# First attention: maxima products from 32-row tiles, four heads at once, and rings of four and two banks

## The chip, the cores and the metric

The kernel runs on one core of one Trainium2 chip. The metric is the device time of one execution in microseconds; the median of several runs is compared. Engines are named as in the profile: PE is TensorE (PEld its weight loads), DVE is VectorE, ACT is ScalarE, POOL is GpSimd, and SP is the engine whose queue issues most DMAs.

## What is computed

The kernel computes two layers over 8 sequences of 512 tokens with 128 features. The change touches the first attention only:

```python
B, S, DIM, HEADS, HEAD_DIM = 8, 512, 128, 16, 8
xn = layernorm(x)
q, k, v = split(xn @ w_qkv)                 # each [8, 16, 512, 8]
scores = einsum('bhqd,bhkd->bhqk', q, k) * HEAD_DIM ** -0.5
attn = softmax(scores)
x = x + (attn @ v) @ w_proj + b_proj + ffn0(xn)   # ffn0: 12 experts mixed by top-3 weights, two layers
x = x + second_layer(layernorm(x))          # a second attention and routed experts
```

A softmax wants the maximum of each row of scores, so that the exponentials stay in range. Any number near the maximum will do, since it cancels in the division.

## The kernel before

The program has three stages, one block of engine programs each. `prepare_and_mix` (L116) normalises the input, makes q, k and v and mixes the 12 experts. `attend` (L781) is the first attention. `second_layer` does the rest. The tiles shared by the first two are made in `build`.

**Stacks.** q and k are kept as sums of three bf16 parts (`PARTS`), so that bf16 products reach fp32 accuracy. The first stage writes the parts to DRAM (`qk_parts`, SP at L257), three stores for q and three for k in each block of one sequence. `gather_stacks` (L95) then loads them as stacks of 72 rows (9 pairs of parts by 8 features) plus 2 rows: `ks` and `qs`, double-buffered over sequences (`par`), 13 DMAs (`LOADS`) for 8 heads, an octet.

**Two kinds of product.** For each of 128 queries of a head (a unit; 4 per head, 32 per octet, 16 octets) PE makes:
- the maxima product (`score`): queries by keys into a score bank, of which DVE takes the row maximum (`maxima`, L905);
- the shifted product (`shifted`): keys by queries into another bank, with the maximum subtracted through the 2 extra rows, of which ACT takes the exponential (`exponentiate`, L985).

Then `values` multiplies the probabilities of four heads by v and a column of ones, each head in a 32-column tile of the array, fp32.

**Order of the work.** An octet is 8 steps (`STEPS`) of four units (`QUAD`). It is written out by hand. In step s PE runs, for j = 0 to 3, one maxima product of three steps later (`LEAD`, which reaches into the next octet) and one shifted product of this step; after j = 1 come the values products of the step before. At fixed steps it also has transposes: of the kept products (after steps 1 and 6), of the attention (2), the projection (3), and of the maxima (5). DVE takes the four maxima of a step in pairs, with `normalize` after the first pair of steps 2 and 7, `add_input` in step 4 of every second octet, and `split_maxima` after step 4. ACT takes the four exponentials, with copies of the accumulated products in steps 0 and 4, of the attention in 3 and of the maxima in 6. The last octet, and the last three steps of the one before, have no maxima products. SP issues `gather_stacks` of the sequence after and sends the split maxima to the stack rows (`put_maxima`, L848).

**Banks.** PSUM has 8 banks: before the change a ring of three for the maxima products, a ring of three for the shifted products, one for the values and one for the rest (`misc`). `slot` gives the bank and `readers` how many readings must be done; PE waits for it before each product (`s_free`, `exp_done`).

**At the seam.** The first 20 maxima products (`EARLY`) are made in the last part of the first stage, one at a time between expert products (`first_scores`, `first_maximum`, L439), in two banks. `attend` starts with the remaining 12 of the first octet and 12 of the second, before any shifted product.

## Time and profile before

| | us |
|---|---|
| median of 3 runs | 1090.89 |
| the runs | 1089.68, 1090.89, 1090.93 |
| the profiled execution | 1089.2 |
| its span, first to last instruction | 1087.5 |

| engine | busy us in the span | share |
|---|---|---|
| PE | 898.4 | 83% |
| PEld | 513.5 | 47% |
| DVE | 832.4 | 77% |
| ACT | 674.2 | 62% |
| POOL | 416.0 | 38% |

The first stage ends near 278 us, the first attention runs from there to about 707 us, and the second layer takes the rest. Busy shares are means over all three stages; a PE that is busy in the records is not PE at its peak, since products overlap and a record outlasts the time to the next one. The mean granted clock of TensorE was 0.922 of 2.4 GHz, with 0.5 meaning 1.2 GHz.

### The profile page before, as it was taken

Reading aid. Unit: us, or ns where it says so; the run is one execution under the profiler, and the core shown is the slowest. Engines: PE = TensorE matmul, PEld = TensorE weight load, DVE = VectorE, ACT = ScalarE, POOL = GpSimd, SP = SyncE. Lnnn points to the kernel's source line nnn. Section 1 sums busy time; section 2 is a strip of 40 time slices with the busy share of each in tenths; the row PEclk is TensorE's granted clock in tenths of the full one; section 3 lists DMA queues with packets and bytes.
Section 4 is the critical chain, followed back from the end, with each engine's and each line's share of the span. In section 5 each row is a group of like instructions: output and inputs, shape, how many; then the busy total and the mean of one; then the engine's idle time right before and its main releaser. Section 6 shows DMA issues by size and latency. Waiting matters only on the chain. (4 is left out here: it accounts for less than half of the span.)

```text
span 1087.5 us, 16646 instructions
## 1 busy us (share of the span) xinstructions
PE 898.4 (83%) x4904; PEld 513.5 (47%) x4904; DVE 832.4 (77%) x1880; ACT 674.2 (62%) x1472; POOL 416.0 (38%) x349
## 2 busy tenths in 40 slices
PE   3899999998899999999999999769898888881112
PEld 1577777775223333333333333247667866771001
DVE  5667666677878888887888887259689837968987
ACT  4788777875267777776777777656335765773120
POOL 4487877876240000000000000000577708854881
PEclk9799999999689999999999999979998999996555
DMA  4333331150612323222222220000013532541222
GB/s 147 74 74 74 74 74 30 48 103 1 196 34 42 63 41 55 46 46 46 45 45 45 45 47 2 1 19 2 27 47 109 145 88 35 121 82 35 29 31 82
DMA packets 80465, 63.78 MB, mean 59 GB/s; under 512 B 8114, under 2 KB 76800, under 8 KB 80128
## 3 DMA queue, kind: packets, MB, share of 16 engines
q1 hardware_dynamic: 69120, 54.39, 22.4%
q0 software_dynamic: 11264, 8.43, 4.4%
q8 instruction: 37, 0.61, 0.2%
q14 instruction: 44, 0.36, 0.1%
HBM read 37.74 MB, written 24.46 MB: 57 GB/s over the span
## 5 line engine op out<-in xcount | busy, mean ns | idle before, releaser
L905 DVE TENSOR_REDUCE mx<-banks 128x1 f32<-128x512 f32 x492 | 311.1, 684 | 57.2 <-PE banks L1026 56.0
L985 ACT ACTIVATE probs<-banks 128x512 f32<-128x512 f32 x512 | 274.0, 602 | 121.1 <-PE banks L1026 121.0
L1026 PE MATMUL banks<-ks,qs 74*128 74x512 bf16 x492 | 195.1, 399 | 2.2 <-DVE identb L895 1.4
L1026 PE MATMUL banks<-qs,ks 74*128 74x512 bf16 x512 | 194.1, 386 | 2.6 <-ACT probs L985 2.4
L1026 PE MATMUL banks<-probs,vw 128*32 128x512 f32 x1024 | 138.5, 613 | 14.3 <-ACT oT L991 12.6
L1403 POOL DMA_INDIRECT x_all<-ys,index x64 | 121.6, 1899 | 71.4 <-DMA ys<-yg 49.0
L541 ACT ACTIVATE w<-banks,C 128x128 f32<-128x128 f32 x384 | 109.6, 374 | 50.8 <-PE banks L621 50.0
L1026 PEld LDWEIGHTS banks<-ks,qs 74*128 74x128 bf16 x492 | 48.3, 98 | 156.0 <-DVE mx L905 118.1
L875 POOL COPY vw<-v_all 128x512 f32<-128x512 f32 (+1 forms) x8 | 4.9, 611 | 293.6 <-PE banks L1026 292.2
L1390 POOL DMA_INDIRECT xs<-rows,index x64 | 74.0, 1156 | 83.7 <-DVE gate_hi L1517 64.9
L314 POOL TENSOR_TENSOR w<-w 128x512 f32<-128x512 f32 x64 | 82.0, 1280 | 51.6 <-ACT w L541 45.5
L1921 PE MATMUL banks<-w,hid 128*128 (+1 forms) x616 | 76.9, 279 | 15.4 <-ACT hid L1791 15.3
L1921 PEld LDWEIGHTS banks<-w,hid 128*128 128x128 f32 x616 | 72.4, 193 | 24.6 <-issue 23.7
L1026 PEld LDWEIGHTS banks<-qs,ks 74*128 74x128 bf16 x512 | 49.9, 99 | 51.6 <-ACT probs L985 11.3
L2066 PE MATMUL banks<-ident,rows 128*128 128x128 f32 x32 | 6.9, 356 | 75.6 <-DVE rows L1578 75.6
L404 DVE TENSOR_TENSOR w<-banks,C 128x512 f32<-128x512 f32 x64 | 43.9, 686 | 19.1 <-PE banks L621 18.9
L417 DVE SCALAR_TENSOR_TENSOR x_all<-banks,C,x_all 128x128 f32<-128x128 f32 x128 | 44.8, 350 | 16.9 <-PE banks L621 13.5
L1026 PEld LDWEIGHTS banks<-probs,vw 128*32 128x32 f32 x1024 | 20.5, 108 | 68.9 <-ACT probs L985 36.0
L621 PE MATMUL banks<-W_high,hT_high 128*128 128x512 f32 x96 | 45.6, 475 | 8.0 <-DVE hT_low L434 5.9
L1921 PE MATMUL banks<-w,xgT 128*128 x180 | 45.4, 396 | 5.4 <-issue 3.6
L295 POOL TENSOR_TENSOR w<-w 128x256 f32<-128x256 f32 x64 | 46.9, 732 | 5.0
L621 PE MATMUL banks<-W_high,x_high 128*128 128x512 f32 x96 | 46.9, 489 | 0.0
(240 smaller groups left out, 1681.5 us busy)
## 6 DMA issues: line engine op xcount, KB each, us to landing
ks<-qk_parts SPq DMA_DIRECT2D x48, 192.0 KB
qs<-qk_parts SPq DMA_DIRECT2D x144, 64.0 KB
qk_parts<-split SPq DMA_DIRECT2D x48, 128.0 KB, 2.4
xs<-zrow SPq DMA_DIRECT2D x10, 580.5 KB, 7.6
xg<-xs SPq DMA_DIRECT2D x22, 258.0 KB, 3.4
ys<-yg SPq DMA_DIRECT2D x22, 256.0 KB, 2.4
w<-in_w SPq DMA_DIRECT2D x2, 2048.0 KB, 12.6
x_all<-in_x SPq DMA_DIRECT2D x8, 256.0 KB, 6.5
```

Of the source, the lines that this page charges most:

```text
L295: pool.tensor_tensor(to[i % 2], a[:, 0:2 * P], a[:, 2 * P:4 * P], ALU.add).then_inc(done, 1)
L314: pool.tensor_tensor(a[0], a[0], a[1], ALU.add).then_inc(summed, 1)
L404: v.tensor_tensor(part[g % JOBS_HELD][:, k * GW:(k + 1) * GW].rearrange("p (e d) -> p e d", d=P), e_bank[n % RING].rearrange("p (e d) -> p ...
L417: ins = v.scalar_tensor_tensor(x, e_bank[n % RING][:, e * P:(e + 1) * P], c[:, e:e + 1], x, ALU.mult, ALU.add)
L541: last = act.activation(part[g % JOBS_HELD][:, k * GW + e * P:k * GW + (e + 1) * P], e_bank[n % RING][:, e * P:(e + 1) * P], ACT.Copy, sca ...
L621: return nc.tensor.matmul(out, lhsT, rhs, start=start, stop=stop)
L905: v.tensor_reduce(mx[:, o, u:u + 1], s_bank[slot(par, o, u)], AX.X, ALU.max).then_inc(s_free, 1)
L985: act.activation(probs[:, s % 2, j, :], e_bank[slot(par, o, s * QUAD + j)], ACT.Exp, scale=SCALE).then_inc(exp_done, 1)
L1026: return nc.tensor.matmul(out, lhsT, rhs, start=start, stop=stop)
L1390: pool.indirect_dma_start(xs[h][:, :], bass.IndirectOffsetOnAxis(index[:, h, c, k:k + 1], 0), rows[:, h * HTILE + k, :], None).then_inc(sc ...
L1403: pool.indirect_dma_start(x_all[:, i * P:(i + 1) * P], None, ys[h][:, :], bass.IndirectOffsetOnAxis(index[:, h, c, k:k + 1], 0), compute_o ...
L1921: return nc.tensor.matmul(o, lhsT, rhs, start=start, stop=stop)
```

## The change

- A new DRAM tensor `leading` and a new tile `lead` hold, for each head, 32 rows: the two leading bf16 parts of q and k in their four pairs (2 x 2 x 8 features). Four heads fill 128 rows. The first stage writes it with four more stores for q and four for k in each block, so SP issues 14 instead of 6. `gather_leading` loads it, two DMAs for an octet.
- The maxima product of head j of four reads rows 32j to 32j + 31 of `ql` and `kl`; it no longer reads the 74-row stack. Its maximum is therefore that of a product of the leading parts. The units of a group of four are four heads at the same queries; so are those of `first_scores`, which still goes one at a time. The maxima are written at a permuted column.
- The maxima products get a ring of four banks, and PE issues all four of a step together after one wait, for the reading of all four of the step before. The shifted products get a ring of two. A step on PE is then: four maxima products, shifted products 0 and 1, values, shifted products 2 and 3.
- The wait for the stacks moves from the first maxima product to the first shifted product of an octet.
- `split`, `xa` and `C3T` move into tiles that are not yet in use (`lead` and `qs`).

```diff
@@ -40,6 +40,10 @@
 
 OCT = 8
 LOADS = PARTS * PARTS + PARTS + 1
+QUAD = 4
+TERMS = 4
+RG = P // QUAD
+LEADS = 2
 EARLY = 20
 ROWS = PARTS * PARTS * HD
 
@@ -110,6 +114,15 @@
                          qk_parts[bass.ds(b, 1), 0, heads, a].rearrange("a h d n -> (a d) h n")).then_inc(s, 16)
 
     sp.dma_start(qs[ROWS:ROWS + 2, par, heads, :], m["zero"][:, None, :].broadcast_to([2, OCT, NTOK])).then_inc(s, 16)
+
+
+def gather_leading(sp, m, b, par, o):
+
+    s = m["lead_loaded"][par][o]
+    quads = slice(o * OCT // QUAD, (o + 1) * OCT // QUAD)
+    for x, t in enumerate((m["ql"], m["kl"])):
+        rows = m["leading"][b, x, quads] if isinstance(b, int) else m["leading"][bass.ds(b, 1), x, quads].rearrange("a q p n -> (a q) p n")
+        sp.dma_start(t[:, par, quads, :], rows.rearrange("q p n -> p q n")).then_inc(s, 16)
 
 
 def prepare_and_mix(nc, ctx, m):
@@ -149,8 +162,9 @@
     ve, sd, r0, nt_, rstd = (sb(n, [P, NTILE]) for n in ("ve", "sd", "r0", "nt_", "rstd"))
     shift = sb("shift", [P, NTILE])
     x_high, x_low = sb("x_high", [P, 2, NTOK], F32R), sb("x_low", [P, 2, NTOK], F32R)
-    split = sb("split", [P, 2, PARTS, NTOK], BF16)
-    xa = sb("xa", [DA, NTOK])
+    split = m["lead"][:, :, 1, 0:PARTS, :]
+    spare = m["qs"][:, 1, :, :].bitcast(F32).rearrange("p h n -> p (h n)")
+    xa, C3T = spare[0:DA, 0:NTOK], spare[0:L + 1, NTOK:2 * NTOK]
     Z = sb("Z", [P, NT * NR, L])
     Zr = sb("Zr", [P, NT * NR, L])
     mx = sb("mx", [P, NT * NR, 8])
@@ -159,7 +173,6 @@
     Mk = sb("Mk", [P, NT * NR, L])
     Sm = sb("Sm", [P, NT * NR])
     C = sb("C", [P, 3, NT * NR, L])
-    C3T = sb("C3T", [L + 1, NTOK])
 
     banks = ctx.enter_context(nc.psum_tensor("banks0", [P, 8, NTOK], F32))
     prep_bank = [banks[:, 0, :], banks[:, 1, :]]
@@ -183,7 +196,7 @@
     rstd_ready = sem("rstd_ready")
     h_bank_t, h_bank_g, h_bank_x = h_bank[:, 0:P], h_bank[:, P:2 * P], h_bank[:, 2 * P:3 * P]
     NPROJ = 3
-    STORES = 16 * 2 * PARTS
+    STORES = 16 * 2 * (PARTS + TERMS)
 
     JOBS = []
     for i in range(NTILE + LAG):
@@ -255,6 +268,11 @@
                     sp.wait_ge(parts_ready, 2 * b + 1 + w)
                     for c in range(PARTS):
                         sp.dma_start(qk_parts[b, w, :, c], split[:, w, c, :]).then_inc(parts_stored, 16)
+                    for c in range(2):
+                        for k in range(2):
+                            at = (2 * c + k if w == 0 else 2 * k + c) * HD
+                            to = m["leading"][b, w].rearrange("q (j r) n -> (q j) r n", j=QUAD)[:, at:at + HD, :]
+                            sp.dma_start(to, split[:, w, c, :]).then_inc(parts_stored, 16)
                 if b == 0:
                     sp.wait_ge(stacks_clear, 1)
                 if b < BLOCKS // 9:
@@ -265,8 +283,10 @@
                     for par in range(2):
                         sp.dma_start(m["ks"][ROWS:ROWS + 2, par, :, :], m["one"][:, None, :].broadcast_to([2, H, NTOK])).then_inc(ones_put, 16)
                     sp.wait_ge(parts_stored, STORES)
+                    gather_leading(sp, m, 0, 0, 0)
                     for o in range(2):
                         gather_stacks(sp, m, 0, 0, o)
+                    gather_leading(sp, m, 0, 0, 1)
             sp.wait_ge(parts_stored, STORES * NB)
             sp.wait_ge(ones_put, 32)
             sp.wait_ge(rows_clear, 16 * 2 * (BLOCKS // 9))
@@ -436,7 +456,8 @@
             def first_maximum(u):
 
                 v.wait_ge(m["s_full"], u + 1)
-                v.tensor_reduce(m["mx"][:, 0, u:u + 1], prep_bank[u % 2], AX.X, ALU.max).then_inc(m["s_free"], 1)
+                at = (u // (QUAD * NT) * QUAD + u % QUAD) * NT + u // QUAD % NT
+                v.tensor_reduce(m["mx"][:, 0, at:at + 1], prep_bank[u % 2], AX.X, ALU.max).then_inc(m["s_free"], 1)
 
             def prepare(b, s):
                 if s == 4:
@@ -707,14 +728,14 @@
             def first_scores(u):
 
                 if u == 0:
-                    pe.wait_ge(m["stack_loaded"][0][0], 16 * LOADS)
-                    pe.wait_ge(ones_put, 32)
+                    pe.wait_ge(m["lead_loaded"][0][0], 16 * LEADS)
                 if u < 2:
                     pe.wait_ge(bank_free[u], 4 * NB)
                 else:
                     pe.wait_ge(m["s_free"], u - 1)
-                h, t = u // NT, u % NT
-                mm(prep_bank[u % 2], m["qs"][0:ROWS + 2, 0, h, t * P:(t + 1) * P], m["ks"][0:ROWS + 2, 0, h, :]).then_inc(m["s_full"], 1)
+                quad, t, j = u // (QUAD * NT), u // QUAD % NT, u % QUAD
+                g = slice(j * RG, (j + 1) * RG)
+                mm(prep_bank[u % 2], m["ql"][g, 0, quad, t * P:(t + 1) * P], m["kl"][g, 0, quad, :]).then_inc(m["s_full"], 1)
 
             def prepare(b, s):
                 if s == 1:
@@ -774,13 +795,11 @@
     sb = lambda n, s, d=F32: ctx.enter_context(nc.sbuf_tensor(n, s, d))
     sem = lambda n: ctx.enter_context(nc.semaphore(n))
     x_all, v_all, ident = m["x_all"], m["v_all"], m["ident"]
-    qk_parts = m["qk_parts"]
-    QUAD = 4
     UNITS = OCT * NT
     STEPS = UNITS // QUAD
     LEAD = 3
 
-    qs, ks, vw, zero, one = m["qs"], m["ks"], m["vw"], m["zero"], m["one"]
+    qs, ks, ql, kl, vw = m["qs"], m["ks"], m["ql"], m["kl"], m["vw"]
     wproj = sb("wproj", [P, P])
     identb = sb("identb1", [P, P], BF16)
     probs = sb("probs", [P, 2, QUAD, NTOK])
@@ -793,13 +812,13 @@
     attT = sb("attT", [P, NTOK])
 
     banks = ctx.enter_context(nc.psum_tensor("banks1", [P, 8, NTOK], F32))
-    RING = 3
-    e_bank = [banks[:, i, :] for i in range(RING)]
-    s_bank = [banks[:, RING + i, :] for i in range(RING)]
+    E_RING, S_RING = 2, 4
+    e_bank = [banks[:, i, :] for i in range(E_RING)]
+    s_bank = [banks[:, E_RING + i, :] for i in range(S_RING)]
     o_bank, misc = banks[:, 6, :], banks[:, 7, :]
 
     w_loaded, w1_loaded, w2_loaded, filled = sem("w_loaded1"), sem("w1_loaded"), sem("w2_loaded"), sem("filled1")
-    stack_loaded = m["stack_loaded"]
+    stack_loaded, lead_loaded = m["stack_loaded"], m["lead_loaded"]
     m_loaded = [sem("m_loaded0"), sem("m_loaded1")]
     v_ready, moments = sem("v_ready"), sem("moments")
     s_full, s_free = m["s_full"], m["s_free"]
@@ -816,16 +835,13 @@
         if not isinstance(value, int) or value > 0:
             eng.wait_ge(s, value)
 
-    def slot(par, o, u):
-
-
-        return ((2 * par + o) * UNITS + u) % RING
-
-    def readers(par, o, b, u):
-
-        at = (2 * par + o) * UNITS + u
-        back = RING if at >= RING else at + 4 * UNITS - max(i for i in range(4 * UNITS) if i % RING == at % RING)
-        return (2 * b + o) * UNITS + (u - back + 1)
+    def slot(ring, par, o, u):
+
+        return ((2 * par + o) * UNITS + u) % ring
+
+    def readers(ring, b, o, u):
+
+        return (2 * b + o) * UNITS + u - ring + 1
 
     def rounds(eng, first, octet, last):
 
@@ -860,6 +876,7 @@
                 if more2:
 
                     ge(sp, e_full, 2 * UNITS * b)
+                    gather_leading(sp, m, b + 1, 1 - pb, o)
                     gather_stacks(sp, m, b + 1, 1 - pb, o)
                 if more1:
                     put_maxima(b + o, (pb + o) % 2, 1 - o)
@@ -902,7 +919,8 @@
                     v.wait_ge(s_full, n + 1)
                     if u == 0:
                         ge(v, m_split, 2 * b + o - 1)
-                    v.tensor_reduce(mx[:, o, u:u + 1], s_bank[slot(par, o, u)], AX.X, ALU.max).then_inc(s_free, 1)
+                    at = (s // NT * QUAD + j) * NT + s % NT
+                    v.tensor_reduce(mx[:, o, at:at + 1], s_bank[slot(S_RING, par, o, u)], AX.X, ALU.max).then_inc(s_free, 1)
 
             def split_maxima(b, o):
 
@@ -982,7 +1000,7 @@
                     act.wait_ge(e_full, g * QUAD + j + 1)
                     if j == 0:
                         ge(act, av_done, g - 1)
-                    act.activation(probs[:, s % 2, j, :], e_bank[slot(par, o, s * QUAD + j)], ACT.Exp, scale=SCALE).then_inc(exp_done, 1)
+                    act.activation(probs[:, s % 2, j, :], e_bank[slot(E_RING, par, o, s * QUAD + j)], ACT.Exp, scale=SCALE).then_inc(exp_done, 1)
 
             def keep_products(b, quad):
                 g = QUAD * b + quad
@@ -1025,26 +1043,31 @@
             def mm(out, lhsT, rhs, start=True, stop=True):
                 return nc.tensor.matmul(out, lhsT, rhs, start=start, stop=stop)
 
+            def loads(n, b, par):
+
+                return 16 * n * (b // 2 + 1) if isinstance(b, int) else 8 * n * (b - par + 2)
+
             def score(b, par, o, s, js=range(QUAD)):
 
                 if s == 0 and js[0] == 0:
-                    pe.wait_ge(stack_loaded[par][o], 16 * LOADS * (b // 2 + 1) if isinstance(b, int) else 8 * LOADS * (b - par + 2))
+                    pe.wait_ge(lead_loaded[par][o], loads(LEADS, b, par))
+                quad, t = o * OCT // QUAD + s // NT, s % NT
+                ge(pe, s_free, readers(S_RING, b, o, s * QUAD + js[-1]))
                 for j in js:
                     u = s * QUAD + j
-                    h, t = o * OCT + u // NT, u % NT
-                    ge(pe, s_free, readers(par, o, b, u))
-                    mm(s_bank[slot(par, o, u)], qs[0:ROWS + 2, par, h, t * P:(t + 1) * P], ks[0:ROWS + 2, par, h, :]).then_inc(s_full, 1)
+                    g = slice(j * RG, (j + 1) * RG)
+                    mm(s_bank[slot(S_RING, par, o, u)], ql[g, par, quad, t * P:(t + 1) * P], kl[g, par, quad, :]).then_inc(s_full, 1)
 
             def shifted(b, par, o, s, js):
 
                 if s == 0 and js[0] == 0:
+                    pe.wait_ge(stack_loaded[par][o], loads(LOADS, b, par))
                     pe.wait_ge(m_loaded[o], 16 * (b + 1))
                 t = s % NT
                 for j in js:
                     h = o * OCT + s // NT * QUAD + j
-                    if j != 2:
-                        ge(pe, exp_done, readers(par, o, b, s * QUAD + j))
-                    mm(e_bank[slot(par, o, s * QUAD + j)], ks[0:ROWS + 2, par, h, t * P:(t + 1) * P], qs[0:ROWS + 2, par, h, :]).then_inc(e_full, 1)
+                    ge(pe, exp_done, readers(E_RING, b, o, s * QUAD + j))
+                    mm(e_bank[slot(E_RING, par, o, s * QUAD + j)], ks[0:ROWS + 2, par, h, t * P:(t + 1) * P], qs[0:ROWS + 2, par, h, :]).then_inc(e_full, 1)
 
             def values(b, par, o, s):
 
@@ -1102,15 +1125,15 @@
                 begin = isinstance(b, int) and b == 0 and o == 0
                 n = 2 * b + o
                 for s in range(STEPS):
-                    for j in range(QUAD):
-                        if s < STEPS - LEAD:
-                            if more1:
-                                score(b + o, (pb + o) % 2, 1 - o, s + LEAD, [j])
-                        elif more2:
-                            score(b + 1, 1 - pb, o, s + LEAD - STEPS, [j])
-                        shifted(b, pb, o, s, [j])
-
-                        if j == 1:
+                    if s < STEPS - LEAD:
+                        if more1:
+                            score(b + o, (pb + o) % 2, 1 - o, s + LEAD)
+                    elif more2:
+                        score(b + 1, 1 - pb, o, s + LEAD - STEPS)
+                    for js in ((0, 1), (2, 3)):
+                        shifted(b, pb, o, s, js)
+
+                        if js[0] == 0:
                             if s > 0:
                                 values(b, pb, o, s - 1)
                             elif not begin:
@@ -2173,8 +2196,12 @@
             m["vw"] = sb1("vw", [P, 2, NT, H, VW])
             m["zrow"] = sb1("zrow", [P, XW])
             m["qk_parts"] = nc.dram_tensor("qk_parts", [NB, 2, H, PARTS, HD, NTOK], BF16, kind="Internal").ap()
+            m["leading"] = nc.dram_tensor("leading", [NB, 2, H // QUAD, P, NTOK], BF16, kind="Internal").ap()
             m["mx"] = sb1("mx1", [P, 2, OCT * NT])
             m["s_full"], m["s_free"] = (first.enter_context(nc.semaphore(n)) for n in ("s_full", "s_free"))
+            m["lead"] = sb1("lead", [P, 2, 2, H // QUAD, NTOK], BF16)
+            m["ql"], m["kl"] = m["lead"][:, 0, :, :, :], m["lead"][:, 1, :, :, :]
+            m["lead_loaded"] = [[first.enter_context(nc.semaphore(f"lead_loaded{p}{o}")) for o in range(2)] for p in range(2)]
             m["stack_loaded"] = [[first.enter_context(nc.semaphore(f"stack_loaded{p}{o}")) for o in range(2)] for p in range(2)]
             with ExitStack() as c:
                 prepare_and_mix(nc, c, m)
```

## Rows read from the trace of the kernel before

**Rows 1.** The page, part 1: busy us, share of the span and instructions

```profile
PE 898.4 (83%) x4904; PEld 513.5 (47%) x4904; DVE 832.4 (77%) x1880; ACT 674.2 (62%) x1472; POOL 416.0 (38%) x349
```

**Rows 2.** Stretches: length, busy us by engine, granted clock, DMA share, GB/s

```profile
400.00:420.00 20.00, 19.09 (x118) 7.19 (x115) 16.70 (x29) 14.31 (x28) 0.61 (x1) 1.00 0.35 53
...
680.00:700.00 20.00, 17.08 (x102) 4.31 (x94) 5.54 (x45) 16.02 (x32) 0.00 (x0) 1.00 0.00 1
```

**Rows 3.** The page, part 5: groups; busy, mean ns, idle time before

```profile
L905 DVE TENSOR_REDUCE mx<-banks 128x1 f32<-128x512 f32 x492 | 311.1, 684 | 57.2 <-PE banks L1026 56.0
L985 ACT ACTIVATE probs<-banks 128x512 f32<-128x512 f32 x512 | 274.0, 602 | 121.1 <-PE banks L1026 121.0
...
L1026 PE MATMUL banks<-probs,vw 128*32 128x512 f32 x1024 | 138.5, 613 | 14.3 <-ACT oT L991 12.6
```

**Rows 4.** Order of time, a plain step: start, us, engine, line, idle before

```profile
434.50 1.07 PE L1026 MATMUL banks<-probs,vw 128*32 128x512 f32 x8
435.49 0.39 PE L1026 MATMUL banks<-ks,qs 74*128 74x512 bf16 x1
...
435.92 2.48 DVE L905 TENSOR_REDUCE mx<-banks 128x1 f32<-128x512 f32 x4 [0.34 <-PE banks L1026]
...
436.14 2.06 ACT L985 ACTIVATE probs<-banks 128x512 f32<-128x512 f32 x4 [0.76 <-PE banks L1026]
...
437.02 0.38 PE L1026 MATMUL banks<-qs,ks 74*128 74x512 bf16 x1
437.32 1.06 PE L1026 MATMUL banks<-probs,vw 128*32 128x512 f32 x8
```

**Rows 5.** Order of time: a weight load that waits for a reduction

```profile
310.38 2.48 DVE L905 TENSOR_REDUCE mx<-banks 128x1 f32<-128x512 f32 x4 [0.51 <-PE banks L1026]
...
311.12 0.10 PEld L1026 LDWEIGHTS banks<-ks,qs 74*128 74x128 bf16 x1 [0.20 <-DVE mx L905]
```

**Rows 6.** Order of time: a step without maxima products

```profile
685.15 1.06 PE L1026 MATMUL banks<-probs,vw 128*32 128x512 f32 x8
...
686.58 2.07 ACT L985 ACTIVATE probs<-banks 128x512 f32<-128x512 f32 x4 [0.50 <-PE banks L1026]
...
687.72 1.07 PE L1026 MATMUL banks<-probs,vw 128*32 128x512 f32 x8
```

**Rows 7.** Order of time on POOL: the copy once per block, six idle times

```profile
450.94 0.61 POOL L875 COPY vw<-v_all 128x512 f32 x1 [49.95 <-PE banks L1026]
...
555.12 0.61 POOL L875 COPY vw<-v_all 128x512 f32 x1 [52.72 <-PE banks L1026]
```

**Rows 8.** Order of time: further work of a block

```profile
430.27 0.60 PE L1066 MATMUL banks<-ident,oT 128*128 128x128 f32 x4
...
432.33 0.25 DVE L922 RECIPROCAL rden<-banks 128x16 f32<-128x16 f32 x1
432.62 0.29 DVE L926 TENSOR_TENSOR att<-banks,rden 128x128 f32<-128x128 f32 x1
...
666.73 1.06 PE L1026 MATMUL banks<-wproj,attT 128*128 128x128 f32 x8
...
669.24 0.68 DVE L932 TENSOR_TENSOR x_all<-banks,x_all 128x512 f32<-128x512 f32 x1
```

**Rows 9.** Order of time: the start of the attention

```profile
279.54 7.27 DVE L905 TENSOR_REDUCE mx<-banks 128x1 f32<-128x512 f32 x12 [0.49 <-PE banks L1026]
...
301.27 0.10 PEld L1026 LDWEIGHTS banks<-ks,qs 74*128 74x128 bf16 x1 [1.66 <-issue]
...
301.93 0.69 DVE L905 TENSOR_REDUCE mx<-banks 128x1 f32<-128x512 f32 x1 [2.14 <-PE banks L1026]
```

**Rows 10.** Stretches of 4 us with a lower granted clock

```profile
304.00:308.00 4.00, 4.00 (x16) 0.74 (x14) 1.70 (x4) 1.45 (x3) 4.00 (x5) 0.55 0.00 0
...
504.00:508.00 4.00, 3.32 (x14) 0.85 (x14) 1.73 (x4) 2.42 (x5) 0.00 (x0) 0.70 0.68 96
```

**Rows 11.** Order of time on SP: the last block's stores

```profile
233.47 7.27 SPq L257 DMA_DIRECT2D qk_parts<-split  x6
```

## The prediction

> **What bounds the kernel now.** I read the page's busy shares first, then the stretches, then the costliest groups, and last the order of time in one step. TensorE (PE) is busy 83% of the span and VectorE (DVE) 77% [rows 1]. That is a mean over three stages, and the change works in the middle one, the first attention, so I look there. Between 400 and 420 us PE is busy 19.1 of 20 us at full clock, DVE 16.7 and ScalarE (ACT) 14.3 [rows 2]. The groups say what fills them: a reduction that takes a row maximum is 684 ns, an exponential 602 ns, and there are 512 of each in 128 steps of four (492 reductions are on record) [rows 3].
>
> One plain step, from one start of the values products to the next, is 437.32 - 434.50 = 2.82 us [rows 4]. In it PE gives 0.99 us to the values products (434.50 to 435.49), then seven intervals between eight 512-column products (435.49 to 437.02, 1.53 us, 0.22 each), and 0.30 from the last product to the values products, 0.09 more than a plain interval (rounded). 0.99 + 1.53 + 0.30 = 2.82: PE is without a gap, so a plain step is bound by PE. The four reductions take 2.48 us together and wait 0.34 us; the four exponentials 2.06 us and wait 0.76. So the reader is to see that DVE has only a third of a microsecond of slack per step. Anything that takes more than that from DVE, or makes it wait, becomes the new bound.
>
> **The handoff that decides.** The old ring of three score banks lets PE refill a bank while DVE reads the next. The new ring of four is refilled as one group: `score` waits once, for the reductions of all four products of the step before, and only then issues four. So in every step DVE has nothing to read from its last reduction until the next first product is there. Two rows price this. From reduction to PE: the reductions of 310.38 start one by one, the first ends 0.68 later at 311.06, and the weight load that waited for it starts at 311.12, so 0.06 us [rows 5]. From PE to reduction: a product started at 435.49 is read at 435.92, 0.43 us [rows 4]. The new DVE cycle is 2.48 + 0.06 + 0.43 = **2.97 us**, against 2.82. I take these two values as they stand, since the wait that replaces them is the same wait; a 32-row product could deliver sooner, which is the fast rival below.
>
> **Part by part.**
> (a) Score products in 32-row tiles. Before: 4 x 0.22 = 0.87 us of PE per step. After, lower bound 0.22 (the four run wholly beside each other), upper bound 0.87 (they don't). The nearest row is the values products, four heads in four 32-column tiles: eight records in 0.99 us [rows 4] where one 613 ns each in series would be 4.9 [rows 3]; they do run beside each other. I take 0.36 for row tiles, with an entry into and an exit from the tile shape of 0.10 each, as the 0.09 at the entry of the values products shows. PE per step is then 0.36 + 0.20 + 0.87 + 0.09 + 0.99 = 2.51 (bounds 2.2 and 3.0), so PE is freed by about 0.3 us, but it sits under DVE's 2.97.
> The Trainium skill (TensorE: Matmul & The Clock Gate, section Packing small matmuls) gives 3.07x for four row tiles of 512 columns. By that the group would be 0.28, and as PE isn't the bound the sum would fall by less than 1 us; no row here shows row tiles.
> The Trainium skill (TensorEngine Tiling, section Key Properties) says that changing the tiling mode drains the array, which speaks against alternating shapes in every step. Read as a whole drain on either side, the 0.10 would be nearer the 0.16 by which a product's record of 0.38 [rows 4] outlasts its interval of 0.22, and the sum would rise by some 4 us; the 0.09 at the values products speaks for less than a whole drain.
>
> (b) Shifted products in a ring of two. Here a product waits for the exponential two before it. The chain is: values start, +0.99 third shifted product, +0.43 exponential, +0.49 the next (2.06 less 0.60, by three, [rows 4]), +0.60 its end, +0.06, the next step's second shifted product, +0.31 values. Sum 2.88. Where no scores are issued and the ring of three lets that second product go ahead, a step is 687.72 - 685.15 = 2.57 [rows 6], so the ring of two costs 0.31 in such a step. Under scores it hides beneath 2.97 by only 0.09.
>
> (c) What else each block of two octets holds. A block is 49.95 + 0.61 = 50.56 us [rows 7], of which 16 x 2.82 = 45.1 are plain steps. The other 5.4 are transposes, the projection and PE's waits for copies. After: 16 x 2.97 = 47.5. DVE's own further work now adds to its cycle: four normalisations at 0.25 + 0.29 + 0.03 = 0.57 and one addition of 0.68 [rows 8], 3.0 together; the split of the maxima (0.4) falls into the handoff. That is 50.5, the lower bound. Transposes (a record of 0.60 with a tail that overlaps, so 0.44) fit beneath DVE now. The projection does not: it waits for ACT's copy of the attention and its 0.9 us (the record of 1.06 without its tail, [rows 8]) end about 0.5 after DVE's cycle. Another 0.5 I give to shape changes where PE also transposes (0 if the entry is free, 1.5 if each is 0.17). So a block is **51.5** (50.5 to 53): +1.0, seven times, +7.0.
>
> (d) The first octet has no such extras: 8 x 0.15 plus one normalisation less its share, +1.5. The last 11 steps hold no scores; 8 of them are plain and cost 0.31 more [rows 6]: +2.5.
>
> (e) The scores ahead of the first octet, at half clock. Twelve reductions run back to back in 7.27 us (rate 0.60); at half clock a load that starts at 301.27 is read at 301.93, 0.66 [rows 9]. Three groups become 3 x 2.48 + 2 x 0.72 = 8.9, +1.6; this happens twice, with one more handoff of 0.7 at the seam: +3.9. After it PE runs at half clock until about 307 (0.55 granted from 304 to 308, [rows 10]), bound by PE; there the thinner group helps: per step, 8 x 0.43 + 2 x 0.99 = 5.4 becomes 5 x 0.43 + 2 x 0.99 + 0.2 = 4.3; of the 12 us until the clock rises some -1.5 come back.
>
> (f) The 20 scores within the mixing stage stay single and change shape twice each, 0.1 to 0.23 a time, between 128-row products, with PE waiting for others in part of that stage: +1 (0 to +4.6).
>
> (g) DMA: eight more stores per block and two more loads per octet, on SP's queue. The six stores of a block take SP 7.27 us to issue, from 233.47 [rows 11]; fourteen take 17, 10 us more, and the last block's stores are still over before the first attention starts at 279 [rows 9]; in the blocks before, the next write of `split` comes some 20 us after the first store is issued, which 17 just meets; the loads are issued an octet and more ahead; ahead of `put_maxima` in SP's order, which waits for ACT's copy anyway. Nothing. The moved tiles (`split`, `xa`, `C3T`) have the same users: nothing. The scattered index of the maxima writes the same element count: nothing.
>
> Sum: 7.0 + 1.5 + 2.5 + 3.9 - 1.5 + 1 = +14.4 on the profiled execution's 1089.2 us: **1103.6**. Its time is 1.7 below the median of the three runs, 1090.89, so I say 1104. Bounds: with (c) between -0.4 and +17 and (f) between 0 and +4.6 the sum is 1095 to 1117.
>
> **Rivals.**
> Row tiles do not run beside each other (the change doesn't do what it says). PE's step is then 3.0, and its own extras, 0.44 x 4 for products, 0.44 for the attention and 0.9, no longer hide: 47.5 + 3.0 + 3.1 = 53.6 per block, +3.0 x 7 = 21, with the rest 28.7: 1118, or up to 1125 with dear shape changes. For it: no row shows row tiles. Against: column tiles do overlap. 0.12.
> The clock falls. At 504 to 508 us the granted clock was 0.70 after a stretch of thin work [rows 10], and the block there took 52.72 + 0.61 = 53.3, 2.8 more than its neighbour [rows 7]. After the change PE idles half a microsecond a step. Against: the last octets, where PE works 0.87 + 0.99 of 2.57 us (72%), kept 1.00 [rows 2]; the new step is 0.36 + 0.87 + 0.99 = 2.2 of 2.97 (75%), if a group of row tiles counts. One fall a block gives +20: 1123; half of the time at half clock, with steps of 4.3, gives +80: 1184. 0.10.
> Faster. The place is the handoff: if a 32-row product is read after 0.25 instead of 0.43, DVE's cycle is 2.79 and the ACT loop of (b) binds at 2.88. The extras of (c), which PE pays in series today, would hide between these two loops; a block of 48.5 gives -2.1 x 7 = -14, with tail, start and (f) +6: 1081. It decides from a handoff under about 0.37 in all, where the sum crosses zero. Against: the 0.43 is the same in every such pair I looked at, and the tail's +2.5 stands regardless. 0.07.
> Even. The same, with the extras only half hidden: 1087 to 1093. 0.05.
>
> **How the numbers follow.** The forecast has 0.66, most of it between 1095 and 1117. A measurement of this kernel can tell about 0.2%, 2.2 us, from no change. Leaving out the fast case below and the far part of the clock case above, the range is 1091 to 1123. Faster 0.07; same 0.08 (the even case and the bottom of the forecast); slower 0.85.
>
> **What would show it.** A plain step of the middle stage at 2.97, with DVE waiting about 0.5 us for PE once in four reductions and PE waiting for DVE before the group; values to values 2.88 in the last octet; blocks of 51.5 between two copies of `vw`; clock 1.00 from 320 to 700. Wrong if the group's wait on DVE is short and blocks are under 50.6, if a group of four takes PE over 0.6, or if the clock leaves 1.00.

## The result, and the profile after

The changed kernel takes 1099.66 us (median of 4 runs, 1096.57 to 1100.26) where the kernel before takes 1090.91 in the same comparison: a ratio of 1.0088, 95% interval 1.0062 to 1.0114. It is slower by 0.9%; the forecast was 1104. The profiled execution has 1100.26 us and a span of 1098.5.

PE gave up 44 us of busy time (page after, parts 1 and 5, against [rows 1]) and the kernel still got slower:

```profile
PE 854.5 (78%) x4904; PEld 477.5 (43%) x4904; DVE 828.0 (75%) x1880; ACT 679.7 (62%) x1472; POOL 414.8 (38%) x349
...
L923 DVE TENSOR_REDUCE mx<-banks 128x1 f32<-128x512 f32 x492 | 308.6, 684 | 66.2 <-PE banks L1044 64.7
...
L1044 PE MATMUL banks<-lead 32*128 32x512 bf16 x492 | 50.8, 403 | 65.8 <-DVE mx L923 63.9
```

The new products show PE waiting 63.9 us for DVE, and DVE waiting 64.7 for PE: a handoff, in which each waits for the other in turn.

The order of time of two plain steps after, beside [rows 4]:

```profile
442.07 0.39 PE L1044 MATMUL banks<-lead 32*128 32x512 bf16 x4 [0.94 <-DVE mx L923]
...
442.40 0.60 PE L1044 MATMUL banks<-qs,ks 74*128 74x512 bf16 x2
442.50 2.48 DVE L923 TENSOR_REDUCE mx<-banks 128x1 f32<-128x512 f32 x4 [0.48 <-PE banks L1044]
...
445.04 0.40 PE L1044 MATMUL banks<-lead 32*128 32x512 bf16 x4 [0.50 <-DVE mx L923]
...
445.46 2.48 DVE L923 TENSOR_REDUCE mx<-banks 128x1 f32<-128x512 f32 x4 [0.48 <-PE banks L1044]
...
448.00 0.39 PE L1044 MATMUL banks<-lead 32*128 32x512 bf16 x4 [0.50 <-DVE mx L923]
```

The group starts at 442.07, 445.04 and 448.00: a step is 2.96 to 2.97 us, set by DVE's 2.48 and an idle 0.48. And the product behind the group of four starts 442.40 - 442.07 = 0.33 us after the group, where four products took 0.87.

The same cycle paces the other steps of a block too, each longer by what DVE or PE does besides:

```profile
409.60 0.39 PE L1044 MATMUL banks<-lead 32*128 32x512 bf16 x4 [0.49 <-DVE mx L923]
...
457.38 0.39 PE L1044 MATMUL banks<-lead 32*128 32x512 bf16 x4 [0.98 <-DVE mx L923]
...
460.35 0.40 PE L1044 MATMUL banks<-lead 32*128 32x512 bf16 x4 [0.50 <-DVE mx L923]
```

From 409.60 to 460.35 are the 16 steps of one block, 50.75 us.

POOL's copy, once per block, against [rows 7]:

```profile
459.52 0.61 POOL L892 COPY vw<-v_all 128x512 f32 x1 [50.12 <-PE banks L1044]
510.52 0.61 POOL L892 COPY vw<-v_all 128x512 f32 x1 [50.39 <-PE banks L1044]
563.48 0.61 POOL L892 COPY vw<-v_all 128x512 f32 x1 [52.34 <-PE banks L1044]
```

Both profiled executions hold one long block (53.3 and 53.0 us), with a lower granted clock in a few us: 0.70 and 0.87 between 504 and 512 us before, 0.68 and 0.89 between 512 and 520 after. Without it the mean block is 50.72 before and 50.80 after (four each). So the blocks did not get longer, though their plain step did.

Marks in the traces cut the time into stages. The marks are DVE's cast at the start of the attention, POOL's third and last copy of `vw` (of eight; the first two lie at the start of the attention), and DVE's last addition to `x_all`:

| us | before | after | difference |
|---|---|---|---|
| start to the cast | 278.45 | 282.20 | +3.8 |
| to the third copy | 71.20 | 75.74 | +4.5 |
| to the last copy, five blocks | 256.23 | 256.19 | 0.0 |
| to the last addition | 100.92 | 103.06 | +2.1 |
| rest of the span | 380.7 | 381.3 | +0.6 |

Of the first +3.8, 0.7 was there by 50 us, ahead of any maxima product, and 3.0 arose after 233 us, where the early products run.

### The profile page after: what moved, and what is told of

Read it like the earlier page. It is cut to its first block and busy times, and to the rows that moved or that the text cites. A ratio compares the mean times of both kernels' runs of the same rounds, so it can differ in the third digit from the quotient of the medians.

```text
span 1098.5 us, 16739 instructions
## 1 busy us (share of the span) xinstructions
PE 854.5 (78%) x4904; PEld 477.5 (43%) x4904; DVE 828.0 (75%) x1880; ACT 679.7 (62%) x1472; POOL 414.8 (38%) x349
## 5 line engine op out<-in xcount | busy, mean ns | idle before, releaser
L923 DVE TENSOR_REDUCE mx<-banks 128x1 f32<-128x512 f32 x492 | 308.6, 684 | 66.2 <-PE banks L1044 64.7
L1003 ACT ACTIVATE probs<-banks 128x512 f32<-128x512 f32 x512 | 278.4, 597 | 120.8 <-PE banks L1044 120.7
L1044 PE MATMUL banks<-qs,ks 74*128 74x512 bf16 x512 | 162.3, 393 | 5.9 <-ACT probs L1003 4.7
L1044 PEld LDWEIGHTS banks<-qs,ks 74*128 74x128 bf16 x512 | 37.1, 96 | 159.0 <-ACT probs L1003 129.2
L334 POOL TENSOR_TENSOR w<-w 128x512 f32<-128x512 f32 x64 | 82.0, 1281 | 56.1 <-ACT w L562 48.3
L1044 PE MATMUL banks<-lead 32*128 32x512 bf16 x492 | 50.8, 403 | 65.8 <-DVE mx L923 63.9
L1044 PEld LDWEIGHTS banks<-lead 32*128 32x128 bf16 x492 | 12.6, 91 | 110.2 <-DVE mx L923 97.3
L339 POOL TENSOR_TENSOR w<-w 128x512 f32<-128x512 f32 x32 | 41.0, 1281 | 6.5 <-DVE w L424 2.5
```

The source lines that it names most:

```text
L334: pool.tensor_tensor(a[0], a[0], a[1], ALU.add).then_inc(summed, 1)
L923: v.tensor_reduce(mx[:, o, at:at + 1], s_bank[slot(S_RING, par, o, u)], AX.X, ALU.max).then_inc(s_free, 1)
L1003: act.activation(probs[:, s % 2, j, :], e_bank[slot(E_RING, par, o, s * QUAD + j)], ACT.Exp, scale=SCALE).then_inc(exp_done, 1)
L1044: return nc.tensor.matmul(out, lhsT, rhs, start=start, stop=stop)
```

## The experiments

**Two waits in place of one.** The theory: the handoff sets the step. The rival: the ring of two sets it at almost the same length.

```diff
-                ge(pe, s_free, readers(S_RING, b, o, s * QUAD + js[-1]))
                 for j in js:
                     u = s * QUAD + j
+                    if j % 2 == 0:
+                        ge(pe, s_free, readers(S_RING, b, o, u + 1))
```

> The changed kernel, but the group of four waits twice: for two banks, then for the other two, so DVE still has products to read while PE refills. If the handoff sets the step (2.48 + 0.49), DVE's wait of 0.48 at every step goes, plain steps fall from 2.96 to the 2.88 of the chain over ACT and the ring of two, a block of two octets from 50.8 to about 49.1 us, the 24 maxima products ahead of the first octet go back from 20.8 to about 16.5 us, and the whole is near 1084. Rival: the ring of two binds anyway, since its chain is only 0.09 shorter; then a block loses under 0.5 us and the whole is near 1093.

Measured: 1089.91 us against 1091.02 for the kernel before, a ratio of 0.9996 (0.9973 to 1.0020). Beside the changed kernel's 1.0088 that is about 10 us better; the two profiled executions differ by 7.0 (1093.21 and 1100.26). The blocks were 50.2 to 51.0 us, and its plain step is 449.07 - 446.19 = 2.88:

```profile
446.19 1.07 PE L1044 MATMUL banks<-probs,vw 128*32 128x512 f32 x8
...
449.07 1.06 PE L1044 MATMUL banks<-probs,vw 128*32 128x512 f32 x8
...
453.75 0.61 POOL L892 COPY vw<-v_all 128x512 f32 x1 [49.75 <-PE banks L1044]
504.39 0.61 POOL L892 COPY vw<-v_all 128x512 f32 x1 [50.02 <-PE banks L1044]
```

From the cast to the third copy it took 353.18 - 282.51 = 70.7 instead of 75.7. So both were half right. Of these 5 us, 2.9 came back ahead of the first shifted product (300.31 - 282.51 = 17.8 for 20.7; 16.5 was expected, and the kernel before takes 16.1). The other 2.1 came back behind it, where the clock also rose sooner (at 312 us, not 319), so that the wait alone is not shown to be their cause. In the middle a block lost only 0.3 (a mean of 50.5 over five, for 50.8): the rival's number, since the chain over ACT and the ring of two holds the step at 2.88.

**The rings of two and four alone**, in the kernel before, 74-row products and waits one by one:

```diff
-    RING = 3
+    E_RING, S_RING = 2, 4
```

The third shifted product of a step now waits for an exponential as well, as it does in the changed kernel.

> The kernel before with the rings of two and four alone, 74-row products and waits one by one. If the ring of two costs 0.31 in a step that holds no maxima products, the last octets take 2.1 us more and a plain step at the end is 2.88; under maxima products PE's 2.82 and the chain's 2.88 nearly meet, a block gets 0.5 to 1.3 us longer and the whole is 1096 to 1103. Rival: ACT's chain is covered by PE's own work in the middle stage, a block stays at 50.7, and only the end is longer, 1093.

Measured: 1099.19 (one run), with blocks of 52.0 and a plain step of 438.35 - 435.25 = 3.10:

```profile
435.25 1.07 PE L1023 MATMUL banks<-probs,vw 128*32 128x512 f32 x8
...
438.35 1.06 PE L1023 MATMUL banks<-probs,vw 128*32 128x512 f32 x8
```

```profile
400.38 0.61 POOL L872 COPY vw<-v_all 128x512 f32 x1 [51.33 <-PE banks L1023]
452.46 0.61 POOL L872 COPY vw<-v_all 128x512 f32 x1 [51.48 <-PE banks L1023]
504.57 0.61 POOL L872 COPY vw<-v_all 128x512 f32 x1 [51.49 <-PE banks L1023]
```

The rings alone cost 1.3 us a block and 8 us in all. That it is the ring of two and not the ring of four is argued, as a fourth score bank with the same waits should hold nothing up; the two were not run apart. At the end, where no score bank is in use, a plain step is 2.88 here too. In the middle it is 3.10, 0.22 more, the time of one product: in this order a maxima product stands inside the chain over ACT. Grouping the four takes it out of there.

**The price of concurrency alone:** the changed kernel with its rings, order and wait, but full rows.

```diff
-                    mm(s_bank[...], ql[g, par, quad, t * P:(t + 1) * P], kl[g, par, quad, :])
+                    mm(s_bank[...], qs[0:ROWS + 2, par, quad * QUAD + j, t * P:(t + 1) * P], ks[0:ROWS + 2, par, quad * QUAD + j, :])
```

The early products have full rows too.

> The changed kernel with its rings, its single wait and its order, but every maxima product from the 74-row stacks, so that the four don't run beside each other. It is the price of concurrency alone: PE gives 0.87 instead of 0.32 to a group, 2.8 a step, still under DVE's 2.96, but its transposes and projection no longer hide. A block goes from 50.8 to about 52.5, the whole, with the mixing stage 3.7 shorter, to 1108. Rival: PE had room for it all; the block stays under 51.3 and the whole near 1098. Maxima of full products, which changes no time.

Measured: 1108.77 (one run), blocks of 52.75:

```profile
407.70 0.61 POOL L894 COPY vw<-v_all 128x512 f32 x1 [52.14 <-PE banks L1046]
460.46 0.61 POOL L894 COPY vw<-v_all 128x512 f32 x1 [52.15 <-PE banks L1046]
```

That four row tiles run beside each other is worth 52.75 - 50.80 = 2.0 us a block here, changes of shape included. In time it is 13 us (1095.63 where only the early products have full rows, the next experiment; one run of each). It is close to what the rival of tiles that don't overlap would have looked like, 0.9 less than I gave it; but full rows have no change of shape, so it isn't quite the same. Together with the rings alone it also says why the block came out even: +1.3 for the rings in the old order, +0.7 for the group with its one wait (52.75 for 52.03), -2.0 for the tiles.

**The early products back on the stacks**, the rest of the change kept:

```diff
-                mm(prep_bank[u % 2], m["ql"][g, 0, quad, ...], m["kl"][g, 0, quad, :])
+                mm(prep_bank[u % 2], m["qs"][0:ROWS + 2, 0, h, ...], m["ks"][0:ROWS + 2, 0, h, :])
```

> The changed kernel, but the 20 products within the mixing stage read the 74-row stacks again, with no change of tile shape. If the shape changes made that stage 3.0 us longer, its end goes from 282.1 back to about 279 us and the whole is near 1096.5. Rival: the more stores and loads on SP's queue made it longer; then nothing moves. That the maxima of these 20 units come from full products changes no time.

Measured: 1095.63 (one run), and the cast at 278.46 as in the kernel before, with all the new stores and loads still there:

```profile
232.58 0.29 DVE L454 TENSOR_TENSOR hT_low<-banks,hT_high 128x128 fp32r<-128x128 f32 x1 [0.85 <-ACT hT_high L572]
...
278.46 0.60 DVE L913 CAST identb<-ident 128x128 bf16<-128x128 f32 x1
```

When the cast comes also depends on the start of the program: this first mark lies between 230.7 and 233.4 us over all the traces. From it to the cast is the fair measure. It is 45.88 us before and here, 45.87 to 45.89 in all the other kernels whose early products have 74 rows, and 48.92 (282.20 - 233.28) in the changed kernel, 48.9 to 49.1 in the two others with early row tiles. So changes of tile shape cost 3.0 us in the mixing stage, 20 times 0.15 us, and SP's longer queue costs nothing.

**Single 32-row products in rings of three.** Rings of three, the old order of one maxima and one shifted product in turn, 32 rows each:

```diff
-    E_RING, S_RING = 2, 4
+    E_RING, S_RING = 3, 3
...
+                    for j in range(QUAD):
...
+                                score(b + o, (pb + o) % 2, 1 - o, s + LEAD, [j])
...
+                        shifted(b, pb, o, s, [j])
```

> The changed kernel with rings of three and three and the old order on PE, one maxima product and one shifted product in turn, the maxima product still from 32 rows. Each change between a 32-row and a 128-row tile shape is then in the open, eight a step. If a change costs 0.1 us, as the first stage suggests (20 single products made it 3.0 us longer), a step is 2.8 + 0.8 and a block of two octets near 64 us (1190 in all). Rival: changes of shape are free and only the group saves time: the block stays at 50.7 and the whole near 1098.

Measured: 1481.77 us (one run), with blocks of 104.7. Neither theory had that. The stretches show why (columns as in [rows 2]), and the order of time what a product costs:

```profile
500.00:520.00 20.00, 20.00 (x57) 4.53 (x56) 9.02 (x15) 8.21 (x14) 0.61 (x1) 0.50 0.41 87
```

```profile
505.62 0.61 PE L1046 MATMUL banks<-qs,ks 74*128 74x512 bf16 x1
...
506.16 0.60 PE L1046 MATMUL banks<-lead 32*128 32x512 bf16 x1
...
506.69 0.61 PE L1046 MATMUL banks<-qs,ks 74*128 74x512 bf16 x1
```

The granted clock fell to 0.50 (1.2 GHz) at 280 us, in the thin work ahead of the first octet, as it fell between 276 and 285 us in the traces of the other kernels. It did not rise again until some 1065 us, 780 us later, behind the last maxima product (1056.87). In between PE's records are busy without a gap in the stretches looked at. Each product took 0.53 us.

**The same, but with full rows for the first two sequences**, so that the clock is up before the loop:

```diff
+                    if isinstance(b, int) and b < 2:
+                        mm(s_bank[...], qs[0:ROWS + 2, par, quad * QUAD + j, ...], ks[0:ROWS + 2, par, quad * QUAD + j, :])
+                    else:
+                        mm(s_bank[...], ql[g, par, quad, ...], kl[g, par, quad, :])
```

The early products come from the stacks as well.

> The kernel with single 32-row products in rings of three, but with the 74-row products for the first two sequences' maxima, so that the clock has risen before the first 32-row product of a loop. If single 32-row products cost only the 0.11 of a shape change each, as their 0.53 at half clock against 0.43 says, and hold the clock once it is up, a block is 16 x 3.65 + 5 = 63 us, the whole near 1170. If such products also let the clock fall, blocks are 104.7 us from the third sequence on, the whole near 1400.

Measured: 1140.35 (one run). The clock was 1.00 from 320 us to the end of the stage, with the same instructions in the loop from about 360 us on:

```profile
500.00:520.00 20.00, 20.00 (x97) 5.32 (x96) 15.57 (x28) 13.57 (x24) 0.00 (x0) 1.00 0.01 3
```

```profile
500.68 1.07 PE L1047 MATMUL banks<-probs,vw 128*32 128x512 f32 x8
...
503.27 0.39 PE L1047 MATMUL banks<-qs,ks 74*128 74x512 bf16 x1
503.60 0.39 PE L1047 MATMUL banks<-lead 32*128 32x512 bf16 x1
503.92 0.39 PE L1047 MATMUL banks<-qs,ks 74*128 74x512 bf16 x1
504.24 1.06 PE L1047 MATMUL banks<-probs,vw 128*32 128x512 f32 x8
```

From one product's start to the next it now takes 0.32 us instead of 0.22, whichever of the two shapes comes first, so each change of shape is 0.10 and a 32-row product that stands alone brings two. A step is 504.24 - 500.68 = 3.56 and a block 60.2, where I had said 3.65 and 63. So in these two runs, one of each kernel, the same loop kept the clock that it began with, half or full.

**Pairs in rings of three:** two concurrent tiles and one wait before each pair of shifted products, early products from the stacks.

```diff
-    E_RING, S_RING = 2, 4
+    E_RING, S_RING = 3, 3
...
                     for js in ((0, 1), (2, 3)):
...
+                                score(b + o, (pb + o) % 2, 1 - o, s + LEAD, js)
...
                         shifted(b, pb, o, s, js)
```

> Rings of three and three, 32-row products in pairs (one wait and two concurrent tiles before each pair of shifted products), early products from the stacks. If the ring of two is what costs and pairs are cheap (0.3 us each), the last octets are as before (2.57 a step), a block is 50.0 to 50.5, and the whole is 1088 to 1092. If each pair costs 0.4, PE is the bound again and a block is 52, 1103. Third: single 32-row products kept the clock at half for the whole attention; if pairs do so too, a block is near 90 us and the whole near 1370.

Measured: 1110.27 (one run). Blocks of 51.3 to 52.0 once the clock was up, between the first two expectations, and the clock came up only within the stretch from 340 to 360 us (a mean of 0.85 puts it near 346), some 40 us later than in the kernel before:

```profile
320.00:340.00 20.00, 20.00 (x70) 3.71 (x69) 10.60 (x20) 8.98 (x18) 0.00 (x0) 0.50 0.37 81
340.00:360.00 20.00, 18.80 (x99) 4.33 (x97) 15.25 (x28) 13.43 (x26) 0.00 (x0) 0.85 0.03 8
```

```profile
452.84 1.06 PE L1047 MATMUL banks<-probs,vw 128*32 128x512 f32 x8
...
455.01 0.39 PE L1047 MATMUL banks<-lead 32*128 32x512 bf16 x2 [0.25 <-DVE mx L926]
455.33 0.61 PE L1047 MATMUL banks<-qs,ks 74*128 74x512 bf16 x2
455.86 1.06 PE L1047 MATMUL banks<-probs,vw 128*32 128x512 f32 x8
```

A step is 3.02: a pair takes 0.32 too, no less than a group of four, and twice a step; and with three banks one of the two pairs, the one ahead of the values products, waits 0.25 for DVE. Here three score banks were too few for pairs.

**Both repairs together:** two waits, and the early products from the stacks (the diffs above).

> Two waits for the group and the 20 early products from the stacks together. The two gains lie in different stages, so they add: 3.7 us off the mixing stage and the 10 us of the two waits, about 1086, which is 0.4% under the kernel before. Rival: the mixing stage's end is hidden behind the loads at the start of the attention; then the whole is no better than with the two waits alone, 1090. The 20 units' maxima come from full products, which changes no time.

Measured: 1088.65 against 1090.10 for the kernel before, ratio 1.0001 (0.9977 to 1.0024). Beside the kernel before, that is no better than two waits alone (0.9996), where 3.7 us were expected; the runs of one kernel on this chip spread over 8 us, so that the times do not settle a step of this size. In its trace the cast is at 277.6 and the last copy at 600.7, both 5 us earlier than with the two waits alone. Of these 5, 1.8 were there by 233 us, a different start of the program; the other 3.2 lie where the early products run, and from the cast to the last copy both take 323 us. So in the traces the gains do add, at 3.2 and not 3.7.

**A wide ring at the end:** in addition, the last octet, which has no maxima products, uses two score banks for its shifted products.

```diff
+    def e_at(b, par, o, u):
+        if isinstance(b, int) and b == NB - 1 and o == 1:
+            return (e_bank + s_bank[0:2])[u % 4], (2 * b + o) * UNITS + (u - 4 if u >= 4 else u - 2 if u < 2 else -2) + 1
+        return e_bank[slot(E_RING, par, o, u)], readers(E_RING, b, o, u)
```

> As the kernel with two waits and early products from the stacks, and the last octet, which has no maxima products, puts its shifted products into a ring of four (the two score banks that are free by then). If the ring of two costs 0.31 in each of its plain steps, they go from 2.88 back to 2.57 and the end comes 1.5 to 2 us sooner: 1086.5 where the kernel before is at 1090, a ratio of 0.997. Rival: with four banks ACT is fed without a gap and a plain step is under 2.5, 3 us sooner. If the ring isn't what sets these steps, nothing moves. The 20 early units' maxima come from full products, which changes no time.

Measured: 1084.32 us against 1091.34 for the kernel before, ratio 0.9949 (0.9923 to 0.9974). This version beats the kernel before by 0.5%, clear of the interval. Its plain steps at the end:

```profile
678.80 1.04 PE L1051 MATMUL banks<-qs,ks 74*128 74x512 bf16 x4
679.22 2.06 ACT L1010 ACTIVATE probs<-banks 128x512 f32<-128x512 f32 x4 [0.50 <-PE banks L1051]
680.36 1.06 PE L1051 MATMUL banks<-probs,vw 128*32 128x512 f32 x8 [0.53 <-ACT probs L1010]
...
682.92 1.06 PE L1051 MATMUL banks<-probs,vw 128*32 128x512 f32 x8 [0.53 <-ACT probs L1010]
```

682.92 - 680.36 = 2.56, the 2.57 of [rows 6] again; in the kernel with both repairs it was 2.88. The rival of a step under 2.5 falls: values wait for the last exponential whatever the ring. From the last copy to the last addition it took 100.8 us, against 103.0 without the wide ring. That is the 2.2 us that this edit is shown to give. Beside the kernel before the ratio moved by more, from 1.0001 to 0.9949; in the trace another 1.3 us lie between the cast and the third copy, where the clock rose sooner (24 us after the cast, not 29), and what the rest is stays open.

## Why the prediction was right, and where it was off

The direction and the mechanism held. *The handoff that decides*: forecast 2.97 a step from 2.48 + 0.06 + 0.43, measured 2.96 to 2.97, with DVE idle 0.48. *(b)*, the chain over the ring of two: forecast 2.88, and it shows in the last octet of the changed kernel:

```profile
697.15 1.06 PE L1044 MATMUL banks<-probs,vw 128*32 128x512 f32 x8
...
700.03 1.06 PE L1044 MATMUL banks<-probs,vw 128*32 128x512 f32 x8
```

700.03 - 697.15 = 2.88. The terms of the sum, each on the stretch that it was about, in the two profiled executions:

| term, us | forecast | measured |
|---|---|---|
| the early products in the mixing stage (f) | +1 | +3.0 |
| the cast to the first shifted product (e) | +3.9 | +4.6 |
| from there to the third copy: first octet, steps at half clock, half a block | +1.5 - 1.5 + 0.5 | -0.1 |
| five blocks (c) | +5 | 0.0 |
| one and a half blocks more (c) | +1.5 | -0.4 |
| the last 11 steps (d) | +2.5 | +2.6 |
| elsewhere, the first 50 us and the second layer | 0 | +1.3 |
| sum | +14.4 | +11.0 |

*(d)*, the end, held: the last 11 steps, from one start of the values products to another, took 701.02 - 671.85 = 29.2 us before and 711.42 - 679.67 = 31.8 after.

*(e)*, the start at half clock, was somewhat short. From the cast to the first shifted product it took 302.94 - 282.20 = 20.7 against 294.58 - 278.45 = 16.1, and each handoff there shows as 0.70 us of idle time:

```profile
289.65 2.49 DVE L923 TENSOR_REDUCE mx<-banks 128x1 f32<-128x512 f32 x4 [0.70 <-PE banks L1044]
...
302.94 1.03 PE L1044 MATMUL banks<-qs,ks 74*128 74x512 bf16 x2
```

The step at half clock was 314.27 - 309.93 = 4.34, as forecast (4.3), but the clock stayed at half until some 319 us instead of 307. From the first shifted product to the third copy of `vw` both kernels take 55.0 us. The forecast had nearly that, +0.5, as the sum of three terms; what the longer stretch at half clock took and what the shorter steps and the octets gave was not measured apart.

The size was off in two terms that went against each other. *(c)*: I gave a block 51.5, +1.0, and the seven blocks +7.0. It was 50.80, +0.1; the lower bound, 50.5, was nearly the truth, and the kernel came within 0.2 of the 50.6 under which I would have called myself wrong. The starts of the groups show what is in a block: 16 steps at 2.96 (47.4), four normalisations at 0.49 each (460.35 - 457.38 = 2.97 for a step without one, 3.45 with one), 0.60 for the addition, 0.58 for the projection and some 0.2 in all for small things. So the cycle was right and the extras were 3.4 instead of 4.0: the 0.5 for changes of tile shape that hinder PE's transposes did not come, presumably because PE's idle half microsecond a step had room for them, and normalisations and addition cost 0.4 less. The projection's 0.5 was real; DVE waits 1.05 instead of 0.48 behind it:

```profile
676.17 1.29 DVE L923 TENSOR_REDUCE mx<-banks 128x1 f32<-128x512 f32 x2 [1.05 <-PE banks L1044]
```

Another 0.16 of the difference was the block that I started from: 50.56 is the shortest of the blocks before, their mean is 50.72.

*(f)*, the single products in the mixing stage: +1 forecast, +3.0 measured, within its bound of 4.6. I had let PE's waits there hide most of it. Two changes of shape of 0.10 each would be 4.0 for 20 products, so by this estimate the waits hid about 1.0.

So the forecast of the direction rests on a mechanism that was seen, but its nearness owes something to luck: the blocks were forecast some 7 us too high, and the early products, the start and 1.3 us elsewhere that no term foresaw made up for about half of it. 14.4 was forecast, 11.1 lie between the two profiled executions (1100.26 - 1089.2) and 8.8 between the medians.

*(a)*: The Trainium skill (TensorE: Matmul & The Clock Gate, section Packing small matmuls) gives 3.07x for four row tiles; here it was 0.87 / 0.33 = 2.6x, with the change of shape behind the group in the 0.33 and the one ahead of it presumably hidden in PE's wait. The Trainium skill also says that a change of tiling mode drains the array (TensorEngine Tiling, section Key Properties). The traces agree that a change costs time: 0.10 us at full clock and 0.53 - 0.43 = 0.10 at half clock, for each change. A group of four has two changes where four single products have eight, and that made it small here.

The rival of tiles that don't overlap fell (0.33 us for four). The fast rival fell with its premise: a 32-row product is read after 0.42 us (445.04 to 445.46), not 0.25. The rival of the clock, a fall in every block, did not come. The clock was 1.00 from 320 to 700 us, apart from the few us between 512 and 520. So the sign "clock leaves 1.00" did appear, but as it had in the kernel before, and it cost no more than there (2.2 us in its block, 2.6 before). Its concern was sound: two experiments with the same tiles used one or two at a time ran into it. What stays open is the dip and the long block around it. The same block is the longest in eight of the nine other traces too, by 0.4 to 1.3 us over the mean of the rest, at a clock of 1.00, so the dip is not the whole of it.

## What to carry to other kernels

Before a ring is refilled in groups, count what its reader has left while the group waits: one wait for the whole ring turns a pipeline into turns. It left the reader idle for 0.48 us a step here, where it had been idle for 0.34 before. Banks moved from one ring to another are not free either; the rings of two and four cost 1.3 us a block in the old order, and the one wait 0.7 more, which was together as much as the tiles won. A freed engine helps only once the next chain is longer than it: PE's 2.82 had set the step before, and above it waited the handoff's 2.97 and ACT's 2.88, within about 5%. The version that won (0.5%) had to shorten three things in three stages: the handoff, the early products and the ring at the end.

A mark in a trace should be compared with a mark close ahead of it. The cast came 3.7 us earlier in one experiment, but 0.7 of that was the start of the program, 200 us ahead of the edit.

## What was not expected of the hardware

The same loop of single 32-row products ran 780 us at half clock, with PE's records busy without a gap in the stretches looked at, when it began at half clock, and at full clock throughout when it began there (104.7 against 60.2 us a block; one run of each). Why is open.

Pairs of tiles, with a shifted pair between, held the clock at half for about 65 us in all, in one run. Groups of four did not do that: they spent 24 to 34 us at half clock (five traces), groups of four full-row products with the same one wait also 34, and single 74-row products 21 to 27 (three traces). Two of the stretches in which the clock rose (granted clock third from the end):

```profile
316.00:320.00 4.00, 4.00 (x20) 0.59 (x16) 2.24 (x5) 2.15 (x6) 0.00 (x0) 0.64 0.00 0
```

```profile
308.00:312.00 4.00, 4.00 (x17) 0.85 (x16) 1.73 (x4) 1.91 (x4) 0.00 (x0) 0.66 0.00 0
```

The first is the changed kernel, whose clock fell near 285 us, the second the one with groups of full rows, where it fell near 276. So the 7 us more at half clock in the changed kernel can't be put down to its row tiles. A change of tile form can still cost far more than its own time, if it uses the tiles one or two at a time and follows a stretch of thin work. And a group of four row tiles takes PE no longer than a pair or a single one between full products: 0.33, 0.32 and 0.32 us to the start of the next product.
